# Summing the chunks of ctx on ScalarE and VectorE before TensorE scores them, in an attention and mixture-of-experts kernel

### What is the reference?

```python
def reference(x, ctx_1024, w, b, gate_w, expert_w):       # x, ctx: (32, 512, 512) fp32
    x = x + attn(layernorm(x), ctx_1024)
    x = x + ffn(layernorm(x), gate_w, expert_w)
    return x

def attn(dec, enc):                                       # w is 1 x 1024
    w_enc, w_dec = w[0][:512], w[0][512:]
    return (dec @ w_dec)[:, :, None] + (enc @ w_enc)[:, None, :] + b[0]

def ffn(x):                                               # 8 experts, top 1, expert_w 8 x 512 x 512
    chosen = argmax(x @ gate_w.T, axis=-1)
    return x + expert_w[chosen] @ x                       # per token
```

### Which lines change?

From step 5 on, the four chunks of ctx are combined before TensorE sees them. ScalarE multiplies chunk 0 in place by its column of weights. VectorE then makes three passes of 128x1024 in fp32, one in each of three neighbouring slots: chunk c times its weights plus the sum so far, written over chunk c. TensorE sums chunk 3 over the partitions with a stationary operand of ones, in four matmuls a step in place of sixteen. ScalarE's pass stands five slots ahead of the step, VectorE's four, three and two ahead, the matmuls in the step's second slot. Steps 0 to 4 stay as they were.

```diff
--- before.py
+++ after.py
@@ -40,6 +40,8 @@
 W_HALF = HC * H
 W_BATCH_E = E // 2
 BLOCK_STEPS = (2, 5)
+MERGED_FROM = 5
+SCALED_AT, MERGED_AT = (-5,), (-4, -3, -2)
 LOAD_BLOCK = STEP_TOKENS // 2
 
 SCORE, ROUTED, RANKED, ENQUEUED, ROWS_AT = 6, 8, 9, 10, 14
@@ -266,6 +268,8 @@
         w_hi_set = sem("w_hi_set")
         w_lo_set = sem("w_lo_set")
 
+        c_scaled = sem("c_scaled")
+        c_merged = sem("c_merged")
         c_scored = sem("c_scored")
         x_scored = sem("x_scored")
         se_copied = sem("se_copied")
@@ -364,6 +368,11 @@
                 return early
             return s if s is not None and s >= EARLY_STEPS else None
 
+        def merge_at(u, offset):
+
+            s, left = divmod(u - offset, TS)
+            return s if left == 0 and MERGED_FROM <= s < NS else None
+
         def scored_at(s, c):
 
             return s * TS + SCORE + c // 2
@@ -532,6 +541,12 @@
                     act.wait_ge(w_lo_set, e - 1)
                 nc.scalar.activation(w_hi[:, e, 0:W_HALF], w_stage[e], ACT.Copy,
                                      scale=w_scale[:, e:e + 1].bitcast(FP32)).then_inc(w_hi_set, 1)
+
+            def scale_ctx(s):
+                k, turn = input_buffer(2 * s)
+                act.wait_ge(c_loaded[k], 16 * turn)
+                nc.scalar.activation(c_in[:, k, 0, :], c_in[:, k, 0, :], ACT.Copy, scale=encw[:, 0, 0:1])\
+                  .then_inc(c_scaled, 1)
 
             def copy_enc_scores(s):
                 act.wait_ge(c_scored, HC * (s + 1))
@@ -604,6 +619,9 @@
                     load_ctx(m)
                 for m in loads_at(u, lambda s, h: scored_at(s, 2 * h + 1)):
                     load_x(m)
+                s = merge_at(u, SCALED_AT[0])
+                if s is not None:
+                    scale_ctx(s)
                 s = step_at(u, 3)
                 if s is not None:
                     copy_enc_scores(s)
@@ -639,6 +657,16 @@
                                             columns[:, c % 2, BLOCK * j:BLOCK * (j + 1)],
                                             start=(c == 0), stop=(c == HC - 1))
                 last.then_inc(c_scored, 1)
+
+            def score_merged(s):
+                pe.wait_ge(se_copied, s)
+                pe.wait_ge(enc, at(ENC, s - 1, "now"))
+                k, turn = input_buffer(2 * s + 1)
+                pe.wait_ge(c_merged, (HC - 1) * (s - MERGED_FROM + 1))
+                for j in range(4):
+                    last = nc.tensor.matmul(ps_e[ROWS * j:ROWS * (j + 1), 0:BLOCK], ones[:, 0:ROWS],
+                                            c_in[:, k, 1, BLOCK * j:BLOCK * (j + 1)], start=True, stop=True)
+                last.then_inc(c_scored, 4)
 
             def transpose_enc(s):
                 pe.wait_ge(se_copied, s + 1)
@@ -797,7 +825,10 @@
                             score(s, c)
                 for c in range(HC):
                     s = step_at(u, c)
-                    if s is not None:
+                    if s is not None and s >= MERGED_FROM:
+                        if c == 1:
+                            score_merged(s)
+                    elif s is not None:
                         score_ctx(s, c)
                 s = step_at(u, SCORE)
                 if s is not None:
@@ -892,6 +923,19 @@
                 if s == 0:
                     dve.wait_ge(g_set, 5)
                 cp(gates[:, :, :, COL_ENC], enc_now[:, :].rearrange("p (b c) -> p b c", b=2)).then_inc(enc, 1)
+
+            def merge_ctx(s, c):
+
+                k, turn = input_buffer(2 * s + c // 2)
+                before, _ = input_buffer(2 * s + (c - 1) // 2)
+                merges = (HC - 1) * (s - MERGED_FROM) + c - 1
+                if c == 1:
+                    dve.wait_ge(c_scaled, s - MERGED_FROM + 1)
+                else:
+                    dve.wait_ge(c_loaded[k], 16 * turn)
+                    dve.wait_ge(c_merged, merges)
+                stt(c_in[:, k, c % 2, :], c_in[:, k, c % 2, :], encw[:, c, 0:1], c_in[:, before, (c - 1) % 2, :],
+                    ALU.mult, ALU.add).then_inc(c_merged, 1)
 
             def enc_totals(s):
                 enc_have(s, "columns")
@@ -1149,6 +1193,10 @@
                     k = half_at(u, offset)
                     if k is not None:
                         work(k)
+                for c in range(1, HC):
+                    s = merge_at(u, MERGED_AT[c - 1])
+                    if s is not None:
+                        merge_ctx(s, c)
                 for e in due(u, PLUS_AT):
                     weights_plus(e)
                 for b in due(u, WIDEST_AT):
```

### What did one profiled run look like?

How to read it: one execution, slowest core, us unless ns; L and a number is a source line. 1 busy time by engine, 2 the same in 40 slices (tenths; PEclk the granted TensorE clock), 3 DMA queues, 4 the chain that set the end, 5 groups by cost and what they waited for, 6 DMA issues and landing times.

```text
span 627.1 us, 14261 instructions
## 1 busy us (share of the span) xinstructions
PE 552.2 (88%) x3703; PEld 287.5 (46%) x3758; DVE 478.9 (76%) x1473; ACT 344.4 (55%) x671; POOL 415.9 (66%) x404
## 2 busy tenths in 40 slices
PE   4602565999999999999999999999999999999993
PEld 2301232545454555454545554555555455555551
DVE  2367983887888888888878787888887978786661
ACT  1168562555555555555465565555555666666640
POOL 2363655767777777777777777777777777757331
PEclk9955577999999999999999999999999999999997
DMA  8999994788979798979797879886827364533110
GB/s 310 426 345 356 397 360 142 201 299 212 324 201 327 204 306 223 326 212 316 205 324 204 314 208 305 233 274 196 269 68 185 92 189 160 170 119 119 65 78 2
DMA packets 63721, 145.27 MB, mean 232 GB/s; under 512 B 32796, under 2 KB 33180, under 8 KB 55968
## 3 DMA queue, kind: packets, MB, share of 16 engines
q0 software_dynamic: 25776, 67.54, 34.1%
q10 hardware_dynamic: 12672, 58.72, 28.4%
q1 hardware_dynamic: 25200, 18.11, 9.4%
HBM read 112.42 MB, written 35.83 MB: 236 GB/s over the span
## 4 chain that ended last, share of the span: by engine, by line
PE 74%; DMA 9%; issue 4%; POOL 4%; DVE 3%; SPq 2%; ACT 2%; ACTq 1%; POOLq 0%
PE ps_mm L762 52%; PE ps_lnT L741 9%; DMA w_all<-in_w_T 5%; PE ps_e L638 4%; PE ps_x L670 3%; DMA xb<-in_x,meta 3%; PE ps_bcast L733 2%; POOL queue L462 2%; DVE w_all L878 2%; PE ps_rows L724 1%; ACT w_all L533 1%; SPq L416 1%; DMA queue<-payload,entry 1%; POOL out L481 1%; POOL xb L475 1%
## 5 line engine op out<-in xcount | busy, mean ns | idle before, releaser
L762 PE MATMUL ps_mm<-w_all,hiT 128*128 x1080 | 323.5, 382 | 0.5
L762 PE MATMUL ps_mm<-w_all,loT 128*128 x540 | 205.4, 380 | 0.0
L475 POOL DMA_INDIRECT xb<-in_x,meta x136 | 149.3, 1098 | 68.6 <-issue 31.5
L584 ACT ACTIVATE hiT<-ps_lnT 128x512 f16<-128x512 f32 x135 | 80.6, 597 | 183.7 <-PE ps_lnT L741 183.1
L481 POOL DMA_INDIRECT out<-res,meta x135 | 135.9, 1007 | 63.9 <-issue 35.7
L462 POOL DMA_INDIRECT queue<-payload,entry x128 | 126.9, 992 | 70.3 <-DVE payload L1003 35.6
L1123 DVE SCALAR_TENSOR_TENSOR res<-ps_mm,pick_scale,xb 128x512 f32<-128x512 f32 x135 | 101.3, 751 | 81.7 <-PE ps_mm L762 79.8
L762 PEld LDWEIGHTS ps_mm<-w_all,hiT 128*128 128x128 f16 x1080 | 99.7, 98 | 126.5 <-issue 25.6
L554 ACT ACTIVATE junk<-xb,meta 128x512 bf16<-128x512 f32 x136 | 97.0, 713 | 29.0 <-DMA xb<-in_x,meta 25.1
L576 ACT ACTIVATE ln<-xb,ln_bias,rstd 128x512 f32<-128x512 f32 x135 | 108.4, 803 | 0.0
L1109 DVE SCALAR_TENSOR_TENSOR xb<-xb,delta,ps_bcast 128x512 f32<-128x512 f32 x136 | 100.6, 739 | 9.7 <-PE ps_bcast L733 8.6
(11 more groups left out here) (122 smaller groups left out, 411.7 us busy)
## 6 DMA issues: line engine op xcount, KB each, us to landing
c_in<-in_ctxT ACTq DMA_DIRECT2D x22, 1024.0 KB, 7.3
x_in<-in_xT ACTq DMA_DIRECT2D x22, 1024.0 KB
w_all<-in_w_T SPq DMA_DIRECT2D x8, 1024.0 KB, 30.1
c_in<-in_ctxT_blocks ACTq DMA_DIRECT2D x6, 1024.0 KB, 10.6
x_in<-in_xT_blocks ACTq DMA_DIRECT2D x6, 1024.0 KB
c_in<-in_ctxT SPq DMA_DIRECT2D x3, 1024.0 KB, 5.4
x_in<-in_xT SPq DMA_DIRECT2D x3, 1024.0 KB
meta<-queue SPq DMA_DIRECT2D x136, 3.0 KB
```

The costliest lines, as they stand in the source:

```text
L475: pool.indirect_dma_start(xb[:, n % X_BUFS, :], None, x_rows, bass.IndirectOffsetOnAxis(ap=meta[:, n, 0:1].bitcast(U32), axis=0), bounds_c ...
L584: nc.scalar.activation(hiT[:, n % 2, :], ps_lnT[:, :], ACT.Copy).then_inc(hi_set, 1)
L762: last = nc.tensor.matmul(ps_mm[:, n % 2, :], lhs[:, n % 2, xs], w[:, bass.ds(e, 1), here].rearrange("p a h -> p (a h)"), start=(k == 0), ...
```

### How fast was the old version?

| | before |
|---|---|
| median of 3 runs | 634.73 us (634.12 to 636.05) |
| the profiled execution's own time | 628.93 us |
| its span | 627.1 us |
| TensorE busy | 552.2 us (88%) |
| VectorE busy | 478.9 us (76%) |
| GpSimd busy | 415.9 us (66%) |
| ScalarE busy | 344.4 us (55%) |
| chain that ended last | TensorE 74%, DMA 9%, issue 4%, GpSimd 4%, VectorE 3% |

### What was predicted before the run?

TensorE was taken to set the pace before, VectorE after the change; a step's gain of about 1.0 us, less a third for loT's lateness, made 0.7 us, 7.7 us in all, to 627.0 us, range 618.0 to 637.0.

### Did it help?

Change in run time: +1.1%.

The changed kernel takes 642.31 us (median of 18 runs), the kernel before beside it 634.81 us (18 runs): ratio 1.0111, 95% interval 1.0084 to 1.0138. The change makes the kernel 1.1% slower, about 7.5 us, where 7.7 us less was forecast. Three of the 18 runs of the changed kernel were over 1.5% above its fastest and count in the medians, but not in the ratio. The profiled execution of the changed kernel took 642.53 us (span 640.7 us), close to its median; that of the kernel before took 628.93 us, 5.9 us under its own. So the two profiles differ by more than the 7.5 us between the medians.

A forecast was written before the change was run, and what follows sets the result against it.

The forecast's parts named there:

- TensorE sets the pace: From step 5 on, TensorE was taken as the limit: busy 98.96 of 100 us between 200 and 300 us.
- TensorE's saving, 1.95 us a step: Scoring of ctx, steps 5 to 15: one chunk of four stays, 1.95 us a step go, 21.5 us, all on the path.
- The cost of a pass, 1.15 us: Each of VectorE's three 128x1024 passes a step was to take about 1.15 us, together 3.45 us.
- ScalarE's pass fits: ScalarE's pass over ctx, at most 1.6 us, was to fit in the 43 of 100 us that ScalarE is idle.
- VectorE becomes the limit and a step gains about 1.0 us: From step 5 on, VectorE occupied 31.0 us a step against TensorE's 30.05 us, so 32.0 us shrinks by about 1.0 us.
- a lateness of loT: Passes delay loT, needed by TensorE's next transposes; about 1.8 us is absorbed, the rest leaves 0.7 us gain a step.
- The way to the other side: Three slots a step: passes push loT beyond its slack, 1.5 us a step lost, 651 us, with half 643 us; slower 0.20.

### Why was the prediction wrong?

The main cause: the change loads an engine that had almost no room, GpSimd, without giving it any instruction. VectorE's three new passes a step read two SBUF inputs, and an indirect DMA that GpSimd starts while one runs ends only some 0.87 us after the pass (1.76 us long in place of 1.01 us for one started 0.39 us into it). With the passes alone, TensorE's sixteen matmuls a step kept, the kernel took 639.13 us against 631.81 us of the kernel before beside it; that is all of the loss of the changed kernel (642.31 against 634.81 us), and GpSimd, beyond the 0.306 us between every two of its DMAs, stood idle for only 0.2 us of 330 us. What TensorE gave up bought nothing: with TensorE's four matmuls in place of sixteen and no passes at all, the kernel took 631.82 us, as before. And when the stores of every other tile were left out of both kernels, which relieves GpSimd, the same change made the kernel 7.7 us faster.

- **"TensorE sets the pace": the step that failed.** The prediction read the limit from TensorE's busy 98.96 of 100 us and looked at VectorE as the only engine that could take over. GpSimd stood at 75.75 us in that very stretch and was passed over. Its busy time leaves out 0.3 us between every two of its DMAs. With them its 24 indirect DMAs a step took 31.7 us of 32.27 us. TensorE (31.8 us a step by its 315.59 us of 320) and GpSimd were two limits side by side, so at most about 0.5 us a step was to be won by relieving TensorE, not 1.95 us. Without the passes the chain of what ended last went 36% through GpSimd and 21% through idle time of no visible cause, and 19% through TensorE.
- **TensorE's saving, 1.95 us a step: right in size, not on the path.** The ctx matmuls fell from 2.6 to 0.64 us a step. Without the passes, TensorE's busy time went from 315.59 to 302.95 us of 320 (at a clock of 0.98) while the kernel stayed at its time.
- **The cost of a pass, 1.15 us: too small by a tenth.** It measured 1.286 us, 3.86 us a step for 3.45 us. It was taken from an operation of twice the columns and 2.347 us, half of which is 1.17 us. This did not decide the sign: with GpSimd relieved the passes cost as much and the change still gained.
- **ScalarE's pass fits: right.** It took 1.135 us, under the bound of 1.6 us.
- **VectorE becomes the limit and a step gains about 1.0 us: of the right size once GpSimd was relieved, the mechanism only in part shown.** With every other tile's stores left out of both kernels, so that GpSimd had 20 DMAs a step, the change took a step from 32.07 to 31.08 us and the kernel from 627.61 to 619.89 us. VectorE was then busy 303.51 of 320 us and waited 5.0 us for products instead of 43.8 us, but the chain went only 12% through it, 17% through GpSimd. That the 7.7 us are the forecast's own number is chance: the forecast had taken a third off for a lateness of loT.
- **The way to the other side: right in direction, wrong in mechanism.** It was to be the passes that push loT, and so TensorE, back. Were that so, the change would have stayed slower with every other store left out; it was 7.7 us faster, and TensorE is never seen to wait for loT in 140 to 480 us of the changed kernel. That this way named 643 us, 0.7 us from the measured time, was luck. In the changed kernel TensorE waits for ScalarE's normalisation (19.7 us in 140 to 480 us, 1.3 us before), ScalarE for the rows that GpSimd gathers (40.5 us, 15.6 us before), and GpSimd's instructions add up to 32.8 us of a step of 33.05 us.
- **Left out: what a stall costs TensorE beyond itself.** Behind an idle stretch of 3 us (to 217.66 us), the mean granted clock from 218 to 222 us was 0.63, between 1.2 and 2.4 GHz. Over 140 to 460 us it was 0.97, where it had been 1.00. With the passes alone it stayed at 1.00 and the kernel lost as much, so the clock is not needed for the loss. How much of the changed kernel's time it holds was not measured by itself.

Two things stay open. By their length in the trace the held instructions add about 1.2 us a step to GpSimd, 0.8 us of it by the passes and 0.4 us by a VectorE comparison that was there before and that GpSimd now meets more often; a step grew by 0.78 us. The rest fits the 0.55 us that GpSimd had left in a step, but no run varied that slack alone. And leaving out every other store made the kernel before itself 6.9 us faster (634.46 to 627.61 us), though the steps of the two profiled executions differ by 0.2 us only; the profiled execution of the kernel before (628.93 us) was faster than each of its 18 timed runs (630.89 us and more), and where those lose their time was not traced.

### What carries over to other kernels?

Before taking work off the busiest engine, add up for every other engine, GpSimd above all, how long its instructions take with the gaps between them; a busy share of 76% (241.86 of 320 us) was a nearly full queue here, as each short DMA instruction was followed by 0.3 us that no row counts as busy. An instruction on one engine can cost time on another that it shares no data with: where GpSimd issues indirect DMAs back to back, a VectorE operation with two SBUF inputs is paid for on GpSimd as well. To test a suspected limit, lighten that engine in both kernels and see whether the change turns; leave work out and put none of it on another engine, as moving the stores to ScalarE made the kernel before slower (645.47 us against 631.81 us).

### What did the runs show of the hardware?

- A GpSimd indirect DMA of 128 rows takes about 1.0 us of the engine, 1.04 us for a gather of 2 KB rows and 0.97 us for a scatter of 24-byte ones, and 0.3 us stand between two when they follow each other: 1.3 us each, nearly the same for both sizes.
- Such an instruction that starts inside a VectorE operation with two SBUF inputs is held until that is over: a start 0.83 us into the pass of 1.28 us made it 1.34 us long, one 0.39 us into it 1.76 us, and, in the kernel with the passes alone, one 0.08 us into it 2.05 us. Starts 0.06 us into a pass or ahead of it cost nothing (0.97 to 1.05 us). A VectorE comparison of bf16 in SBUF (0.69 us, one a half step) did this too, up to 1.53 us in the changed kernel. In the kernel before it lengthened 2 of 245 to over 1.15 us (1.48 and 1.49 us).
- The passes are not lengthened by a GpSimd indirect DMA that already runs: all 33 took 1.276 to 1.316 us.
- The finish and the mix, which read PSUM and one SBUF tile, run beside GpSimd's DMAs without lengthening them: those that start inside one took 1.00 to 1.03 us on average and none over 1.05 us, before and after the change.
